# Two heads' turning, scores and attention one behind the other, ahead of the four tiles of projection that belong to both

### Which function is being tuned?

```python
def _L0_xattn_ref(hidden_states, key_value_states, attention_mask, position_bias, ln_weight, w_q, w_k, w_v, w_out):
    x = _rmsnorm(hidden_states, ln_weight)
    h_q = (x @ w_q.T).reshape(b, lq, H, DH)
    h_k = (key_value_states @ w_k.T).reshape(b, lk, H, DH)
    h_v = (key_value_states @ w_v.T).reshape(b, lk, H, DH)
    score = jnp.einsum('bqhd,bkhd->bhqk', h_q, h_k)
    score = score + position_bias[None]
    score = jnp.where(m, score, -jnp.inf)
    score = jax.nn.softmax(score, axis=-1)
    score = jnp.where(m, score, 0.0)
    attn = jnp.einsum('bhqk,bkhd->bqhd', score, h_v).reshape(b, lq, H * DH)
    out = attn @ w_out.T
    return hidden_states + out

x = x + tanh(g_xattn) * _L0_xattn_ref(_layernorm(x), ctx, mask, ...)
x = x + tanh(g_ffn) * _L0_ffn_ref(_layernorm(x), ...)   # 16 experts, 2 per token, and a shared one
```

### Which lines change?

TensorE's loop goes in pairs of heads from head 2 on: turning, score and attention of the first head, the same of the second, and then the four tiles of `project_out` (or the five of `project_v`) that both had. ScalarE, VectorE and the stores on SyncE are put into an order that goes with it; the split of the projection's weights stands after the second of the four additions, a pair ahead of its use. No operation is added or removed.

```diff
@@ SyncE
                 if i < G:
-                    for m in (AHEAD, FILL[0], FILL[1], FILL[2])[i]:
+                    for m in (AHEAD, FILL[0], FILL[1], ())[i]:
                         keep_v(m)
...
                 if i == G:
-                    for m in FILL[3]:
+                    for m in (*FILL[2], *FILL[3]):
                         keep_v(m)
@@ TensorE
-            for i in range(H - 2):
-                g, j = divmod(i, G)
+            for i in range(2):
                 turn_probs(i)
                 score(i + 2)
                 attend(i)
+                for m in FILL[i]:
+                    project_v(m)
+            for i in range(2, H - 2, 2):
+                g, j = divmod(i, G)
+                for n in (i, i + 1):
+                    turn_probs(n)
+                    score(n + 2)
+                    attend(n)
                 if g == 0:
-                    for m in FILL[j]:
+                    for m in (*FILL[j], *FILL[j + 1]):
                         project_v(m)
                 else:
-                    for t in (2 * j, 2 * j + 1):
+                    for t in range(2 * j, 2 * j + 4):
                         project_out(g - 1, t)
@@ ScalarE
+            for i in range(2, H - 2, 2):
+                take_pT(i)
+                exps(i + 2, 0)
+                take_attn_hi(i)
+                take_pT(i + 1)
+                exps(i + 2, 1)
+                take_attn_hi(i + 1)
+                exps(i + 3, 0)
+                if i < G:
+                    take_v(FILL[i][0])
+                exps(i + 3, 1)
...
@@ VectorE
+            for i in range(2, H - 2, 2):
+                g, j = divmod(i, G)
+                bias_and_max(i + 2)
+                take_attn_lo(i)
+                bias_and_max(i + 3)
+                take_attn_lo(i + 1)
+                both_normalised(i + 2)
+                if g:
+                    add_out(g - 1, 2 * j)
+                both_normalised(i + 3)
+                if g:
+                    add_out(g - 1, 2 * j + 1)
+                if j == 2:
+                    split_wo(g)
+                if g:
+                    for t in (2 * j + 2, 2 * j + 3):
                         add_out(g - 1, t)
```

More of the change, by code:

```diff
@@ L1544, in _ @@
             act.wait_ge(kq_stored[(STEPS - 1) % 2], stores(STEPS - 1))
-            for i in range(H):
-                g = i // G
+            for i in range(2):
                 take_pT(i)
[L1548 to L1551, removed]
+                exps(*((1, 1), (3, 0))[i])
                 take_attn_hi(i)
[L1553 to L1561, removed]
+                take_v(FILL[i][0])
+                exps(*((2, 0), (3, 1))[i])
+                for m in FILL[i][1:]:
+                    take_v(m)
                 if i == 0:
                     exps(2, 1)
+            for i in range(2, H - 2, 2):
[7 more added lines that the diff above has]
+                if i < G:
+                    take_v(FILL[i][0])
+                exps(i + 3, 1)
+                if i < G:
+                    for m in (*FILL[i][1:], *FILL[i + 1]):
+                        take_v(m)
+            for i in (H - 2, H - 1):
+                take_pT(i)
+                take_attn_hi(i)
             def split_w12(n):
@@ L1953, in _, with both_normalised, split_wo @@
             dve.wait_ge(ln_ready, B)
[L1954 to L1965, removed]
+            def both_normalised(i):
+                normalise(i, 0)
+                normalise(i, 1)
+            def split_wo(g):
+                split(wo_hi[g % 2][:], wo_lo[g % 2][:], wo_raw[g % 2][:], wo_in, 16 * (g + 1), wo_split)
+            for i in range(2):
+                both_normalised(i + 1)
+                bias_and_max(i + 2)
                 take_attn_lo(i)
@@ L1968, in _ @@
                     split_wv_last(1)
-                if g and i < H - 1:
-                    for t in (2 * j, 2 * j + 1):
-                        add_out(g - 1, t)
[L1972 to L1976, removed]
+            both_normalised(3)
+            for i in range(2, H - 2, 2):
+                g, j = divmod(i, G)
+                bias_and_max(i + 2)
+                take_attn_lo(i)
[11 more added lines that the diff above has]
+                    for t in (2 * j + 2, 2 * j + 3):
+                        add_out(g - 1, t)
+            take_attn_lo(H - 2)
+            for t in (4, 5):
+                add_out(NG - 2, t)
+            dve.wait_ge(small_done, 1)
+            dve.wait_ge(late_in, 16)
+            split_wo(NG - 1)
+            for t in (6, 7):
+                add_out(NG - 2, t)
+            for t in range(B):
+                add_residual(t)
+            take_attn_lo(H - 1)
             def w12_lo_part(buf, count):
```

### What does the profiler show before the change?

One profiled execution on the slowest core, in us unless ns is written; L12 is line 12 of the kernel. 1 busy time (PEld: TensorE's weight loads), 2 busy tenths in 40 slices (PEclk: granted clock), 3 DMA queues, 4 the chain that ended last, 5 costly groups with the idle time before them and its releaser, 6 DMA issues.

```text
span 939.9 us, 14146 instructions
## 1 busy us (share of the span) xinstructions
PE 926.8 (99%) x4983; PEld 762.9 (81%) x4983; DVE 680.8 (72%) x1136; ACT 390.2 (42%) x976; POOL 271.9 (29%) x251
## 2 busy tenths in 40 slices
PE   9999999999999999999999999999999999999997
PEld 7888888888888788888888988989989887775553
DVE  6877889666666854654758787877878877796776
ACT  6334444333233332312655454555545425324342
POOL 1253333434242143002212232222222202125643
PEclk9999999999999999999999999999999999999999
DMA  7657453545455545457948556375562508764438
GB/s 257 219 204 247 140 196 134 185 151 179 158 173 185 181 176 188 154 201 261 328 164 298 191 184 231 112 261 163 193 243 100 183 1 332 280 235 135 143 101 286
DMA packets 66885, 182.20 MB, mean 194 GB/s; under 512 B 7439, under 2 KB 11807, under 8 KB 65280
## 3 DMA queue, kind: packets, MB, share of 16 engines
q1 hardware_dynamic: 61184, 170.00, 51.8%
q0 software_dynamic: 3840, 10.49, 3.5%
q10 hardware_dynamic: 1792, 0.80, 0.3%
HBM read 122.54 MB, written 60.83 MB: 195 GB/s over the span
## 4 chain that ended last, share of the span: by engine, by line
PE 75%; DVE 6%; issue 1%; DMA 1%; POOL 0%; ACT 0%; DVEq 0%
PE ps_job L853 7%; PE ps_job L855 7%; PE ps_job L854 7%; PE ps_attn L1069 6%; PE ps_score L1041 6%; PE ps_attn L1314 4%; PE ps_turn L1055 3%; PE ps_job L1326 2%; PE ps_score L913 1%; PE ps_attn L913 1%; PE ps_attn L915 1%; PE ps_score L915 1%; PE ps_score L914 1%; PE ps_attn L914 1%; PE ps_score L984 1%; PE ps_attn L983 1%
## 5 line engine op out<-in xcount | busy, mean ns | idle before, releaser
L784 POOL TENSOR_TENSOR score_bias<-mask_bias,pos_bias 128x1024 f32<-128x1024 f32 x32 | 76.8, 2400 | 292.4 <-DVE probs L1914 183.2
L1387 ACT ACTIVATE probs<-probs,neg_max 128x128 f32<-128x128 f32 x256 | 99.5, 392 | 95.7 <-DVE neg_max L1917 95.7
L745 POOL TENSOR_TENSOR w_sum<-w_raw 128x256 f32<-128x256 f32 x30 | 23.5, 785 | 175.6 <-PE ps_score L915 75.0
L1069 PE MATMUL ps_attn<-pT,v_s 128*128 128x128 f32 x512 | 62.7, 276 | 0.4 <-ACT pT L1377 0.2
L1041 PE MATMUL ps_score<-kq_s 128*128 128x128 f32 x512 | 62.4, 275 | 0.0
L1069 PEld LDWEIGHTS ps_attn<-pT,v_s 128*128 128x128 f32 x512 | 59.8, 192 | 1.0 <-ACT pT L1377 0.7
L1041 PEld LDWEIGHTS ps_score<-kq_s 128*128 128x128 f32 x512 | 59.8, 192 | 0.2
L1941 DVE TENSOR_TENSOR acc<-ps_job,acc 128x512 f32<-128x512 f32 x56 | 37.9, 686 | 29.7 <-PE ps_job L855 29.7
L1377 ACT ACTIVATE w_hi<-w_raw 128x768 fp32r<-128x768 f32 (+3 forms) x38 | 31.3, 823 | 61.8 <-PE ps_attn L915 27.6
L1377 ACT ACTIVATE w_hi<-w_sum 128x1024 fp32r<-128x1024 f32 x30 | 31.8, 1061 | 56.1 <-POOL w_sum L750 56.1
L1914 DVE TENSOR_TENSOR probs<-ps_score,score_bias 128x512 f32<-128x512 f32 x64 | 43.7, 683 | 15.1 <-PE ps_score L1041 12.5
(11 more groups left out here) (481 smaller groups left out, 2654.2 us busy)
## 6 DMA issues: line engine op xcount, KB each, us to landing
kq<-st SPq DMA_DIRECT2D x32, 1024.0 KB, 4.9
kq_s<-kq SPq DMA_DIRECT2D x64, 512.0 KB, 4.5
v_s<-v_all SPq DMA_DIRECT2D x8, 2048.0 KB, 10.4
w_raw<-wa_dram SPq DMA_DIRECT2D x31, 512.0 KB, 5.7
v_all<-st SPq DMA_DIRECT2D x24, 512.0 KB, 3.7
wo_raw<-wo_dram SPq DMA_DIRECT2D x8, 1024.0 KB, 7.4
ew_s<-ew_dram SPq DMA_DIRECT2D x4, 2048.0 KB, 12.9
v_raw<-wv_dram SPq DMA_DIRECT2D x11, 512.0 KB, 6.5
```

The source lines that it names most:

```text
L784: nc.gpsimd.tensor_tensor(score_bias[:], mask_bias[:], pos_bias[:, i % 2].unsqueeze(1).broadcast_to([P, B, P]), ALU.add).then_inc(bias_rea ...
L1069: last = nc.tensor.matmul(ps_attn[half][:, cols(b)], v_s[g % 2][:, BH * half + b, cols(j)], pT[:, half, cols(b)], start=True, stop=True)
L1387: last = nc.scalar.activation(probs[i % 2][:, half, b], probs[i % 2][:, half, b], ACT.Exp, bias=neg_max[:, i % 2, half, b:b + 1], accum_ou ...
```

### What were the times without the change?

| | |
|---|---|
| time, median of 3 | 941.36 us |
| profiled execution, span | 939.9 us |
| TensorE (PE) busy | 926.8 us, 99% |
| VectorE (DVE) busy | 680.8 us, 72% |
| ScalarE (ACT) busy | 390.2 us, 42% |
| GpSimd (POOL) busy | 271.9 us, 29% |
| granted TensorE clock | 9 or more tenths in all 40 slices |
| load of a head's keys or queries (`kq_s<-kq`, 512 KB) | 4.5 us from issue to landing, median of 64 |

### Faster or slower?

Run time stayed within half a per cent, up by 0.44%.

The kernel after takes 945.9 us, the median of six runs (944.88 to 947.44), against 941.38 us for six runs of the kernel before. The ratio is 1.0044, with a 95% interval of 1.0031 to 1.0057: slower by 4.5 us, above the predicted range.

What follows compares the result with a forecast made beforehand. The prediction took TensorE to set the pace of the whole loop. Waits of 1.4 us less 0.4 us for fewer switches made it about 1 us slower: 942.0 us, range 940.2 to 943.9.

Steps and rivals of the forecast that it cites:

- TensorE sets the pace and works without gaps: Whole loop: one head's projection, turning, score and attention add to 9.89 of 9.90 us, so matmuls follow without a gap.
- the second attention of a pair finds its banks free: Within a pair, the first attention's bank comes free half a microsecond to one before the second wants it; no stall.
- The rival that the prediction named for a slower kernel: Attention's bank free a quarter microsecond late in each of 13 pairs: 3.3 us, about 945 us; slower given 0.16.
- the scores of heads 5 and 7 wait for their loads: Loads issued behind the value tiles' stores make TensorE wait some 0.7 us at each score, 1.4 us in sum.
- the exponentials, normalising and additions fit beneath the four tiles: In steady pairs this work fits beneath four tiles of 2.7 us each, so it adds no stall.
- fewer switches give at most 0.4 us: Switches between projection and other matmuls are halved: 13 pairs times at most 0.03 us gain at most 0.4 us.

### Why was the prediction wrong?

**The main cause.** The change lets the second score of a pair come some 9 us sooner than it came head by head (that of head 5 was due at 478.5 us, where the turning ahead of it ended, and began at 487.3 us in the kernel before), but SyncE's queue still issued the loads for heads 5 and 7, keys and position bias alike, behind the stores of the value tiles, each of which waits for TensorE. So TensorE waited for keys, and a late position bias put GpSimd's addition on top of VectorE's normalisation, so that TensorE waited for VectorE too. With these stores moved behind the loads, and nothing else altered, the changed kernel took 941.17 us in place of 945.9, which can't be told from the kernel before (ratio 0.9994, 0.9984 to 1.0003).

**That TensorE sets the pace and works without gaps: right.** Before, the heads of a pair took 9.91 and 9.94 us one after the other, 19.85 together, and a pair without waits takes 19.79 or 19.83 us after.

**That the second attention of a pair finds its banks free: right.** In no pair of the kernel after does TensorE wait for the banks of the attention. The rival that the prediction named for a slower kernel, a quarter of a microsecond lost there in each of 13 pairs, did not occur.

**That the scores of heads 5 and 7 wait for their loads, 0.7 us each: right in kind, too small.** The waits were 0.88 and 1.11 us, 2.0 in place of 1.4. Part of the miss is a mixed reading: the forecast took the start of head 2's turning from the chain, 473.98 us, and the issue of the load from the timeline, where the turning starts at 473.82. From that start the load is issued 1.24 us later, before and after alike, and the forecast wait comes to 0.86 us. Behind each of them the scores also took longer: 2.05 us busy for the 16 matmuls where 1.95 is usual, and 1.89 us from the first score to the first attention where 1.79 is usual. With the position bias loaded early but the stores left where the change put them, the stretch from head 2 to head 30 took 282.76 us; with the stores moved as well it took 280.06. So the stores cost 2.7 us by these waits and what follows from them; from start to start the two scores began 1.04 and 1.28 us late.

**That the exponentials, normalising and additions fit beneath the four tiles: the step that failed.** The forecast put late additions at nothing; they cost 2.8 us of the timed medians. It counted each VectorE operation at its usual length and took no account of when GpSimd works. In the new order GpSimd's addition of mask and position bias for the next pair falls beside the normalisation, and there `row_scale`, an operation on 128x4 elements that makes the factors of the normalisation, waits for it: 0.55 us in place of 0.16 in the steady pairs, which costs TensorE nothing, and up to 2.16 us where the position bias landed late. All 14 of the `row_scale` that were over 0.2 us long ended within 0.03 us of GpSimd's operation, at 592.45 and 592.42 us for one. In the pair of heads 4 and 5 VectorE also waited 2.27 us for the late sum itself; in the pair of heads 12 and 13, at 590 us, it did not, and TensorE still waited 0.79 us for the addition. With GpSimd's operation cut to 0.46 us, by leaving out the bias of seven of the eight sequences, no `row_scale` was over 0.17 us, and the kernel took 942.83 us. The reciprocal just before, with one input, took its 0.17 us beside GpSimd's operation. The Trainium skill, "SBUF — State Buffer", section "Who interferes with whom", states that a VectorE instruction with two SBUF inputs contends with a GpSimd instruction that reads SBUF, calls the shared ports an exclusive lock, and says that issue order decides who blocks; the ends that fall together, with GpSimd the first to start, agree.

**What made the position bias late.** SyncE issues it in the same queue. Head 7's stood behind the stores; head 8's came right behind a load of 2 MB of values and one of 1 MB of keys and queries, was issued at 501.15 us and let GpSimd start at 513.44, 12.2 us from issue to landing where 5.1 was the median of the 32 loads of this kind. The Trainium skill, "DMA: Bandwidth & Descriptors", section "Queues, rings and completion order", states that each DMA engine consumes a queue's descriptors in ring order; the landing behind the large loads agrees. This delay alone is not new: in the kernel before head 8's bias took 13.0 us, and nothing waited for what it held up. What is new is that the pairing leaves little slack: in the kernel before head 12's bias landed at 546.23 us and GpSimd took it at 552.55, after the change it landed at 548.65 and was taken at 548.87, and head 16's, which took 6.3 us from issue to landing in place of 5.1, put GpSimd's addition on the normalisation in the pair of heads 12 and 13. With the position bias issued two heads earlier the kernel took 943.09 us, 2.8 less than 945.9, and TensorE waited for no addition. This and the stores overlap: the 1.6 us that TensorE waited for an addition in the pair of heads 4 and 5 go by either.

**That fewer switches give at most 0.4 us: too small.** With the stores behind the loads and the position bias early nothing waits, and the stretch takes 280.06 us against 281.20 before: 1.14 us for what are 14 pairs and not 13. From start to start, eight of these pairs gained 0.02 to 0.05 us each, 0.39 in all; the other six, whose first head had followed a split of weights in the kernel before, gained 0.12 to 0.13 each, 0.75 in all. So I estimate 0.05 us a pair for the switches, 0.7 in all, and the rest for the split, which no longer stands just ahead of the projection; no run moved the split alone. The bound of 0.03 per head rested on a head of 9.90 us, the shorter of two lengths, some 9.90 and 9.94, that take turns in the kernel before.

The forecast sum was 1.4 us lost and 0.4 gained. By the runs it was 2.7 us for late keys, about 2.8 to 3.5 for late additions (943.09 against 945.9 us timed, 282.76 against 286.22 us for the stretch), and about 1.1 gained.

### What carries over to other kernels?

When work of TensorE is pulled together, each load that feeds the pulled work has to be placed anew in its queue, ahead of stores that wait for TensorE: here that order alone was worth 4.7 us (941.17 in place of 945.9). Before calling VectorE's work hidden, lay GpSimd's operations beside it in the timeline, since a tiny operation with two inputs in SBUF can last nearly as long as GpSimd's: 2.16 us beside one of 2.39 here. Look for small loads behind large ones in the same queue, and at how much slack they have before their use: one took 12.2 us here where 5.1 is the median, and the same delay had cost nothing before the change.

### What was not expected of the hardware?

A VectorE operation of 128x4 elements took up to 2.16 us where 0.16 is usual, and each long one ended with GpSimd's operation. The kernel before had two, of 1.00 us at 469.27 and 2.06 us at 480.86 us, and TensorE did not wait for an addition there. A load of 64 KB landed after 12.2 us behind larger ones in its queue, 13.0 us in the kernel before, where the medians are 5.1 and 4.5.
